# Borders between the stages of a four-stage attention kernel: order of the first loads and of the count openings

### Which function is being tuned?

```python
def reference(x, ...):                       # x (4, 2048, 256) f32
    xn = layernorm(x)                        # no scale, no shift
    q, k, v = (xn @ W.T + b for Wq, Wk, Wv)  # 16 heads of 16
    s = causal_softmax_attention(q, k, v) @ Wo.T + bo
    g = xn
    for l in range(2):                       # two local-attention layers
        h = shift_token(g)                   # half of the channels moved by one token
        q, k, v = split(h @ wqkv[l])         # 8 heads of 64, l2norm, scale, rotary
        g = g + window_attention(q, k, v, window=128) @ wo[l]
        h = layernorm(shift_token(g)) * lg[l] + lb[l]
        a, b = split(h @ w1[l] + b1[l])
        g = g + (a * gelu(b)) @ w2[l] + b2[l]
    return x + s * silu(g)
```

### Which lines change?

- `prepare`: SyncE loads the first tile of x ahead of everything and the second behind the weights. The split of the weights on DVE stands behind the norm of chunk 0. PE waits for the identity alone before the first transposition, and for the weights before the first projection. The row loads of ones move from ScalarE's queue to SyncE's.
- End of `prepare`: ScalarE issues the first half's 12 loads of group 0 in threes, in the turns of chunks 11 to 14, and the load of v with the fourth three. The second half's 12 loads are issued by SyncE at the start of `attend`. The last two rounds of the loop are unrolled for this.
- `attend`: SyncE's store of a split weight item stands first in a round, not behind the row and output stores.
- `layers`: SyncE issues the first x, then its rotary table, then the identity and the window mask; the counts are opened without a wait for these constants, and the two engines that use them wait at the first use. The waits ahead of the first layer's remaining weights are dropped.

```diff
@@ -86,7 +86,7 @@
-def staggered(eng, count, *stages):
+def staggered(eng, count, *stages, after=0):
@@ -99,7 +99,7 @@
     lead = last + last % 2
-    rounds = (count - lead) // 2
+    rounds = (count - lead) // 2 - after
     for n in range(lead):
@@ -116,18 +116,29 @@
+def load_rows(eng, G, h, i, early, parts_v):
+    v, b, hg = G % 2, G // NGROUP, G % NGROUP
+    cols = slice(h * SEQ // 2, (h + 1) * SEQ // 2)
+    side, j, f = i // (2 * NSTACK), i // 2 % NSTACK, i % 2
+    dst, pick, o = ((early["qs"], STACK_Q, 0), (early["ks"], STACK_K, NGROUP))[side]
+    row = f * HALF + j * A_HD
+    eng.dma_start(dst[row:row + A_HD, v, :, cols].bitcast(F32),
+                  parts_v[pick[j], f, :, hg + o, :, b, cols]).then_inc(early["loaded"][v][h].sem, 16)
+def load_v(eng, G, early, v_v):
+    v, b, hg = G % 2, G // NGROUP, G % NGROUP
+    eng.dma_start(early["v_in"][:, v], v_v[:, b, hg]).then_inc(early["v_loaded"][v].sem, 16)
 def load_group(eng, G, early, parts_v, v_v):
-    v, b, hg = G % 2, G // NGROUP, G % NGROUP
     for h in range(2):
-        cols = slice(h * SEQ // 2, (h + 1) * SEQ // 2)
-        for dst, pick, o in ((early["qs"], STACK_Q, 0), (early["ks"], STACK_K, NGROUP)):
-            for j, s in enumerate(pick):
-                for f in range(2):
-                    row = f * HALF + j * A_HD
-                    eng.dma_start(dst[row:row + A_HD, v, :, cols].bitcast(F32),
-                                  parts_v[s, f, :, hg + o, :, b, cols]).then_inc(early["loaded"][v][h].sem, 16)
-    eng.dma_start(early["v_in"][:, v], v_v[:, b, hg]).then_inc(early["v_loaded"][v].sem, 16)
+        for i in range(4 * NSTACK):
+            load_rows(eng, G, h, i, early, parts_v)
+    load_v(eng, G, early, v_v)
@@ -198,16 +211,24 @@
...
         def _(sp):
-            sp.dma_start(ident[:, :], ident_d).then_inc(consts, 16)
+            sp.dma_start(x_in[:, 0], x_v[:, 0]).then_inc(x_loaded[0].sem, 16)
+            sp.dma_start(ident[:, :], ident_d).then_inc(ident_in, 16)
             for j in range(3):
...
             sp.dma_start(bv_row[:, :], bv.partition_broadcast(P)).then_inc(consts, 16)
+            sp.dma_start(x_in[:, 1], x_v[:, 1]).then_inc(x_loaded[1].sem, 16)
             for t in x_stored + parts_stored + v_stored:
                 t.open(sp)
+            sp.wait_ge(ones_set, 1)
+            for i in range(8):
+                row = i // 4 * HALF + SROWS
+                sp.dma_start(ks[row:row + 1, i // 2 % 2, i % 2].bitcast(F32), ones[:, :]).then_inc(ones_in, 16)
             def load(n, u):
+                if isinstance(n, int) and n < 2:
+                    return
                 sp.wait_ge(xn_ready.sem, xn_ready.at(n - 2))
@@ -258,15 +279,8 @@
...
-            def one_row(i):
-                row = i // 4 * HALF + SROWS
-                act.dma_start(ks[row:row + 1, i // 2 % 2, i % 2].bitcast(F32), ones[:, :]).then_inc(ones_in, 16)
-            act.wait_ge(ones_set, 1)
             for i in range(8):
                 mask_rows(i)
-                one_row(i)
-            act.wait_ge(w_split, 5)
@@ -275,33 +289,46 @@
             def second(n, u):
+                act.wait_ge(w_split, 4)
                 act.wait_ge(qk_done.sem, qk_done.at(n))
...
                        .then_inc(qhi_ready.sem, 1)
-            staggered(act, NCHUNK, lambda n, u: None, first, second)
-            for u in range(2):
-                for t in (v_stored[u], parts_stored[u]):
-                    act.wait_ge(t.sem, t.at_turn(CPB - 2 + u, u))
-            load_group(act, 0, early, *group_views(qk_d, v_d))
+                if isinstance(n, int) and n >= EARLY_FROM:
+                    load_early(n - EARLY_FROM)
+            def load_early(turn):
+                if turn == 0:
+                    for u in range(2):
+                        for t in (v_stored[u], parts_stored[u]):
+                            act.wait_ge(t.sem, t.at_turn(CPB - 2 + u, u))
+                for i in range(3 * turn, min(3 * turn + 3, 4 * NSTACK)):
+                    load_rows(act, 0, 0, i, early, parts_v)
+                if turn == 3:
+                    load_v(act, 0, early, group_v)
+            EARLY_FROM = NCHUNK - 5
+            parts_v, group_v = group_views(qk_d, v_d)
+            staggered(act, NCHUNK, lambda n, u: None, first, second, after=2)
...
         def _(dve):
-            dve.wait_ge(consts, 96)
-            dve.tensor_scalar(w_raw[:, :, 0:DIM], w_raw[:, :, 0:DIM], A_SCALE, None, ALU.mult).then_inc(w_split, 1)
-            dve.wait_ge(w_split, 1)
-            dve.tensor_copy(w_hi[:, :, :], w_raw[:, :, :]).then_inc(w_split, 1)
-            dve.tensor_copy(bcol_s[:, 2:4], bcol[:, 2:4]).then_inc(w_split, 1)
-            dve.tensor_scalar(bcol_s[:, 0:2], bcol[:, 0:2], A_SCALE, None, ALU.mult).then_inc(w_split, 1)
-            dve.memset(gate[:, 0:1], 0.0).then_inc(w_split, 1)
-            dve.wait_ge(w_split, 5)
-            dve.tensor_tensor(out=w_lo[:, :, :], in0=w_raw[:, :, :], in1=w_hi[:, :, :].bitcast(F32),
-                              op=ALU.subtract).then_inc(w_split, 1)
-            dve.wait_ge(init, 1)
             for t in (xn_ready, qlo_ready, v_ready):
                 t.open(dve)
+            dve.memset(gate[:, 0:1], 0.0).then_inc(gate_set, 1)
+            dve.wait_ge(gate_set, 1)
+            def split_weights():
+                dve.wait_ge(consts, 80)
+                dve.tensor_scalar(w_raw[:, :, 0:DIM], w_raw[:, :, 0:DIM], A_SCALE, None, ALU.mult).then_inc(w_split, 1)
+                dve.wait_ge(w_split, 1)
+                dve.tensor_copy(w_hi[:, :, :], w_raw[:, :, :]).then_inc(w_split, 1)
+                dve.tensor_copy(bcol_s[:, 2:4], bcol[:, 2:4]).then_inc(w_split, 1)
+                dve.tensor_scalar(bcol_s[:, 0:2], bcol[:, 0:2], A_SCALE, None, ALU.mult).then_inc(w_split, 1)
+                dve.wait_ge(w_split, 4)
+                dve.tensor_tensor(out=w_lo[:, :, :], in0=w_raw[:, :, :], in1=w_hi[:, :, :].bitcast(F32),
+                                  op=ALU.subtract).then_inc(w_split, 1)
@@ -317,6 +344,8 @@
...
                                       ALU.subtract, ALU.mult).then_inc(xn_ready.sem, 1)
+                if isinstance(n, int) and n == 0:
+                    split_weights()
@@ -337,12 +366,11 @@
...
             dve.tensor_copy(masks[:, :, :, :], stage[:, :, :, :]).then_inc(w_split, 1)
-            dve.wait_ge(w_split, 7)
+            dve.wait_ge(w_split, 6)
...
         def _(pe):
-            pe.wait_ge(consts, 96)
-            pe.wait_ge(w_split, 6)
+            pe.wait_ge(ident_in, 16)
@@ -354,6 +382,7 @@
             def second(n, u):
+                pe.wait_ge(w_split, 5)
                 pe.wait_ge(lo_ready.sem, lo_ready.at(n))
@@ -569,8 +598,11 @@
...
         def _(sp):
+            for i in range(4 * NSTACK):
+                load_rows(sp, 0, 1, i, early, parts_v)
             for t in m_stored + o_stored + [parts_out]:
                 t.open(sp)
             def load(G, _):
@@ -632,8 +664,8 @@
             def around(do):
-                do("row_out", 1); do("out", -3); do("row_out", 2); do("out", -2); do("out", -1); do("load", 1)
-                do("row_out", 3); do("out", 0); do("item_out", -1); do("row_out", 4); do("keep", 0)
+                do("item_out", -1); do("row_out", 1); do("out", -3); do("row_out", 2); do("out", -2)
+                do("out", -1); do("load", 1); do("row_out", 3); do("out", 0); do("row_out", 4); do("keep", 0)
                 do("item_in", 1)
@@ -1055,8 +1087,6 @@
...
         def _(sp):
-            sp.dma_start(ident[:, :], ident_d).then_inc(consts, 16)
-            sp.dma_start(wmask[:, :, :], wmask_d).then_inc(consts, 16)
             x_stored.open(sp)
@@ -1076,17 +1106,25 @@
...
                                            ("w2", w2_hi, w2_lo, ("w2m_done",))):
-                    for u in used:
+                    for u in used if l else ():
                         sp.wait_ge(S[u].sem, S[u].at(B, 0))
...
             def fetch(B, l, b, c, more):
-                wait(sp, "x1_ready", B, (c - 1) * KT)
+                if B or c > 1:
+                    wait(sp, "x1_ready", B, (c - 1) * KT)
                 if l:
...
                 first = 0 if c else 1
+                if B == 0 and c == 0:
+                    sp.dma_start(xt[:, 0, :, 1:], x_v[:, 0, 0, :, 0:CHUNK]).then_inc(x_loaded[0].sem, 16)
+                    sp.dma_start(rot[:, 0].rearrange("p t a d -> p (t a d)"),
+                                 split_d["rot"][0, :, 0:TPC * 4 * HD]).then_inc(x_loaded[0].sem, 16)
+                    sp.dma_start(ident[:, :], ident_d).then_inc(consts, 16)
+                    sp.dma_start(wmask[:, :, :], wmask_d).then_inc(consts, 16)
+                    return
                 sp.dma_start(rot[:, c % 2].rearrange("p t a d -> p (t a d)"),
@@ -1392,7 +1430,6 @@
...
             dve.wait_ge(init, 4)
-            dve.wait_ge(consts, 32)
             for n in ("sum_ready", "ssm_ready", "qn_ready", "rt_ready", "r_ready", "ql_ready", "k_ready",
```

(9 more changed lines are left out.)

### Where does the old version spend its time?

One profiled execution on the slowest core, in us unless ns is written; L12 is line 12 of the kernel. 1 busy time (PEld: TensorE's weight loads), 2 busy tenths in 40 slices (PEclk: granted clock), 3 DMA queues, 4 the chain that ended last, 5 costly groups with the idle time before them and its releaser, 6 DMA issues. The chain is left out here.

```text
span 4460.3 us, 89967 instructions
## 1 busy us (share of the span) xinstructions
PE 4282.7 (96%) x31000; PEld 2871.7 (64%) x31000; DVE 3535.4 (79%) x8630; ACT 3260.9 (73%) x7769; POOL 1365.6 (31%) x1830
## 2 busy tenths in 40 slices
PE   7899999999999999799999999999999999999988
PEld 6644444444444443577777777777777777777767
DVE  7699889999988985777777777777777777777745
ACT  2267777777877778678778787877878778787853
POOL 3212222222222222433333333333333333333303
PEclk9889999999999999999999999999999999999989
DMA  8823343333443330200000000010100000000007
GB/s 286 295 43 62 71 102 71 77 56 57 77 76 59 80 63 28 82 15 20 25 20 25 20 25 15 20 53 25 70 15 20 25 20 25 20 25 15 20 19 297
DMA packets 177898, 269.89 MB, mean 61 GB/s; under 512 B 79024, under 2 KB 105264, under 8 KB 176688
## 3 DMA queue, kind: packets, MB, share of 16 engines
q1 hardware_dynamic: 173344, 260.27, 21.5%
q10 hardware_dynamic: 4112, 4.00, 0.4%
HBM read 158.25 MB, written 105.38 MB: 59 GB/s over the span
## 5 line engine op out<-in xcount | busy, mean ns | idle before, releaser
L731 ACT ACTIVATE a_pt<-a_ring 128x512 f32<-128x512 f32 (+3 forms) x2560 | 1168.6, 546 | 328.7 <-PE a_ring L848 319.2
L781 DVE TENSOR_REDUCE a_mx<-a_ring 128x1 f32<-128x512 f32 (+2 forms) x1904 | 1155.8, 666 | 81.8 <-PE a_ring L862 58.6
L1148 POOL TENSOR_TENSOR l_rn<-l_ssm,l_half 128x8 f32<-128x8 f32 x256 | 428.4, 1674 | 1222.4 <-DVE l_ssm L1407 1222.4
L862 PE MATMUL a_ring<-s_ks,s_qs 48*128 48x512 f32 (+3 forms) x2560 | 616.8, 429 | 27.6 <-PEq L136 16.6
L886 PE MATMUL a_ot<-a_pt,a_vt 128*32 128x512 f32 (+3 forms) x5120 | 606.3, 548 | 2.1 <-POOL a_pt L671 1.0
L848 PE MATMUL a_ring<-s_qs,s_ks 49*128 49x512 f32 (+3 forms) x2560 | 603.3, 438 | 1.7 <-DVE a_mx L781 0.2
L1237 ACT ACTIVATE l_pr<-l_pr,l_negm 128x256 f32<-128x256 f32 (+1 forms) x1024 | 503.1, 504 | 2.5 <-DVE l_negm L1459 2.1
L862 PEld LDWEIGHTS a_ring<-s_ks,s_qs 48*128 48x128 f32 x2560 | 298.0, 192 | 307.2 <-DVE a_mx L781 136.0
L848 PEld LDWEIGHTS a_ring<-s_qs,s_ks 49*128 49x128 f32 x2560 | 280.9, 187 | 318.4 <-DVE a_mx L781 112.1
L1253 ACT ACTIVATE l_pr<-l_pr,l_rden 128x256 f32<-128x256 f32 (+1 forms) x1024 | 455.9, 504 | 0.2 <-DVE l_rden L1467 0.2
L1155 POOL TENSOR_TENSOR l_work<-l_work,e_rot 128x512 f32<-128x512 f32 x256 | 343.9, 1344 | 220.9 <-DVE l_work L1415 220.8
(11 more groups left out here) (176 smaller groups left out, 8851.0 us busy)
## 6 DMA issues: line engine op xcount, KB each, us to landing
qk_d<-p_parts SPq DMA_DIRECT2D x16, 2048.0 KB, 10.3
s_qs<-qk_d SPq DMA_DIRECT2D x180, 128.0 KB, 6.5
s_ks<-qk_d SPq DMA_DIRECT2D x180, 128.0 KB, 9.5
e_rot<-rot_s SPq DMA_DIRECT2D x32, 512.0 KB, 3.9
x_d<-l_dx SPq DMA_DIRECT2D x32, 512.0 KB, 2.7
e_xt<-x_d SPq DMA_DIRECT2D x24, 513.0 KB, 4.9
p_x_in<-x SPq DMA_DIRECT2D x16, 512.0 KB, 9.1
x_d<-p_xt SPq DMA_DIRECT2D x16, 512.0 KB, 5.3
```

Source lines behind the costliest of these rows:

```text
L731: act.activation(pt[:, (g * STEPS + s) % NPT, 2 * piece + f, q0:CHUNK], bank("step", g, k, f)[:, q0:CHUNK], ACT.Exp).then_inc(exp_done.sem, 1)
L781: dve.tensor_reduce(mx[:, pr, f:f + 1, t, kc], ring[:, banks[f], 0:w], AX.X, ALU.max)\
L862: mm = pe.matmul(bank("unit", G, n, f)[:, 0:w], qs[rows, v, pr, q0:q0 + P], ks[rows, v, pr, kc * CHUNK:kc * CHUNK + w], start=True, stop=k ...
L1148: pool.tensor_tensor(out=rn[:, a * HEADS:(a + 1) * HEADS], in0=ssm[:, a * HEADS:(a + 1) * HEADS], in1=half[:, 0:HEADS], op=ALU.pow).then_i ...
```

### How fast was the old version?

| what | value |
|---|---|
| median of 3 runs | 4455.68 us (4454.51 to 4462.21) |
| profiled execution, its own time | 4462.02 us |
| span of its profile | 4460.3 us |
| busy over the span | PE 96%, DVE 79%, ACT 73%, POOL 31% |
| DVE's first norm begins | 13.94 us |
| weights' split on DVE, before it | 8.37 to 11.75 us |
| first projection on PE begins | 26.42 us |
| PE busy, 40 to 180 us | 137.6 of 140 us |
| DMA moved, 60 to 110 us | 385 GB/s, share 105.8% |
| last store of v of `prepare`, issue to landing | 12.1 us |
| DVE busy, 200 to 240 us | 39.9 of 40 us |
| the middle of `attend`: a group's split of one weight item on POOL | 784.93 to about 790.5 us |
| SyncE's next instructions there | 824.87 us (rows), 872.81 us (that item's store) |
| PE idle at the start of `layers` | 19.6 us |

### What did the forecast say?

PE was taken to pace the preparation and DVE the attention's first 40 us, so border savings reach the end whole: 5 + 2.5 + 6.5 = 14 us, giving 4441.5 us, between 4435 and 4449 us in 8 of 10 cases.

### Faster or slower?

The kernel needs nearly the same time, 0.32% less.

| | before | changed kernel |
|---|---|---|
| median of 20 runs each | 4464.50 us (4454.51 to 4475.99) | 4452.16 us (4439.40 to 4458.46) |
| ratio | 1 | 0.9968 (0.9961 to 0.9974) |
| span of the profile | 4460.3 us | 4449.5 us |

The ratio is worth 14.3 us (11.6 to 17.4) of 4464.5 us; the two medians lie 12.3 us apart, within that interval. The kernel before is not the 4455.68 us of its first three runs: over 20 it takes 4464.5 us.

The account below looks back on a forecast made before the run.

Parts of the forecast that it names:

- the base: Time of the unchanged kernel, 4455.68 us, from which the forecast took 14 us to reach 4441.5 us.
- what the borders save reaches the end whole: Whole kernel: PE paces the preparation, DVE the attention's first 40 us, so all 14 us should reach the end.
- Start, forecast 5 us: Start of the preparation: x loaded first, second norm at about 13.3 instead of 18.46 us, everything behind 5 us earlier.
- Border to the attention, forecast 2.5 us more: End of preparation: loads divided between the last chunks and behind the border; only 2.5 us counted, as early loads delay stores.
- ScalarE's row of loads ends the stage before: Before: attention starts at 195.01 us, 0.9 us after ScalarE's last load is issued; the last store holds until 192.3 us anyway.
- with the loads divided the stores end the stage: End of preparation: with half the loads among the last chunks and half behind the border, stores end the stage; 2.5 us.
- loads set among the chunks would delay stores: Last chunks of preparation: DMA engines nearly full, so early loads delay the stores; hence only 2.5 us counted there.
- Border to the layers, forecast 6.5 us: Attention to layers: item's store issued a round earlier, about 2 us, and x not behind the constants, 4.5 us.
- 2 us for the item's store: End of the attention: last item's store lands near 1782 us; issued a round earlier, the output store ends it, about 2 us sooner.
- 4.5 us for x behind the constants: Start of the layers: x no longer waits for the constants, 4.5 us.
- The way to the other side: Attention: item's store ahead holds SyncE, rows 1.5 us late in 15 groups, 22 us, about 4464 us; slower by over 0.2%: 0.04.
- a longer stretch at the lower clock: PE stays longer at its lower clock; named as a smaller risk, without a size or a chance of its own.

### Why the change gained 14 us, and why the forecast of the time missed

The kernel became faster by 14.3 us (11.6 to 17.4; ratio 0.9968). In the two profiles PE begins the attention 7.0 us earlier (188.00 instead of 195.01 us), through the earlier start and the shorter border together, and the gap between the attention's last output store and PE's first product of the layers is 7.2 us shorter (11.6 instead of 18.7 us): 14.2 us at the borders. The timed runs show the second part by itself, with a ratio of 0.9977. The first part by itself they don't show clear of noise.

**The step that failed: the base.** The forecast took 14 us from 4455.68 us, the median of three runs, and wrote "so 4441.5 us" (4441.7, rounded), with 4435 to 4449 us as the range. The saving was what was measured. The base was not: over 20 runs the unchanged kernel took 4464.5 us, between 4454.5 and 4476.0. Its first three runs lay at 4454.5, 4455.7 and 4462.2; two of them are faster than each of the 17 that followed. Its profiled execution took 4462.0. 4464.5 less 14.3 is about 4450; the changed kernel took 4452.2. The range of 14 us left almost nothing for an error of the base, though single runs of the kernel before lie 21 us apart. Whether the first three runs were low by chance or by the occasion isn't known.

**The saving was right in its sum, and partly by luck in its terms.** The forecast also said that what the borders save reaches the end whole. In the two profiles it doesn't: of 14.2 us at the borders 10.8 us are left at the end of the span. The attention took 1.9 us more (1585.0 instead of 1583.0 us from PE's first product to the last output store), and the first finished chunk of the layers kept 5.2 of the 7.2 us. Behind that chunk nothing more is lost: to the end all eight profiles take 2522.7 to 2524.9 us.

**Start, forecast 5 us.** x was to be loaded first, with the weights' split behind the first norm. In five profiles with this start the store of chunk 0 goes out at 33.6 to 34.9 us, in three without it at 38.8 to 40.1: means 34.2 and 39.6, 5.4 us. Alone, in two lots of runs, it gave ratios of 0.9993 and 0.9991, 3 and 4 us, whose intervals just reach 1. The term was about right; how much of it arrives at the end is bounded only loosely.

**Border to the attention, forecast 2.5 us more.** In the two profiles the start is worth 6.5 us at chunk 0, of which 2.1 us are lost among the later chunks, and the border gives 2.6 us, so that only 0.5 us of the 7.0 are the border's net. (On the page before, this border shows as eight tenths for PE in the second of the 40 slices.) Other executions give another split: two of the unchanged preparation began the attention at 195.01 and 196.47 us, two of the changed one at 188.00 and 187.51 us, 8.0 us apart on average, and 8.0 less 5.4 for the start is 2.6.

The forecast said that ScalarE's row of loads ends the stage before. In the profile before it does: the attention began 0.9 us behind the last load, at 195.01 us. But of four profiles with all 25 loads in that row, only two are so; in the other two PE began 1.1 us behind the landing of the last store, at 196.47 and 199.36 us. It said that with the loads divided the stores end the stage, and in the changed kernel PE began 1.1 us behind the landing of the last store. And it said that loads set among the chunks would delay stores on nearly full DMA engines: the median store of q and k took 14.4 us instead of 10.4, at a DMA share of 106%.

What does the work was not separated in the forecast. It is the second half's 12 loads behind the border: from the issue of the last store of v to PE's first product 12.1 to 12.8 us pass in the four profiles that have them there, and 14.8 to 23.9 us in the four that have them in ScalarE's row. With all loads of the first half behind the last chunk again, and only the second half's behind the border, the attention began at 187.61 us and the ratio was 0.9967. The loads among the chunks cost 0.6 and 1.6 us in two profiles, in stalls on older stores, and nothing shows that they return more. The move of the second half's loads alone, with the old start, had a ratio of 0.9998 (0.9989 to 1.0008), too small for the timed runs.

With 25 loads in one row, the landing of the last store varies: it took 12.1 and 15.4 us with the old start, and 12.4 and 22.8 us in two executions of one kernel with the new one; the last of these made the attention start at 199.36 us. With the second half's loads behind the border it took 10.2 to 11.1 us. A page of the Trainium skill, DMA: Bandwidth & Descriptors, in its section Queues, rings and completion order, says that each DMA engine serves the queues that have work in turn, a packet at a time. These traces agree in part: beside 25 loads of ScalarE's queue the store took 12.1 to 22.8 us, beside 13 it took 10.2 and 11.1. But it took 11.1 us in the changed kernel too, where that queue moved only 0.38 MB between 170 and 200 us, and the 12.4 and 22.8 us stand beside the same 3.67 MB. What made the landing so late in one execution is open.

**Border to the layers, forecast 6.5 us.** Two terms, 2 us for the item's store that the attention waited for at its end and 4.5 us for x behind the constants. The gap on PE went from 18.7 to 11.6 us, 7.1 to 7.2 us. With the item's store put back alone it was 3.3 us longer at the store's place, so that term was 3.3 us rather than 2 and the other about 3.9. This part alone had a ratio of 0.9977 (10.3 us, 6.3 to 14.7), the largest of the three and the only one that is clear by itself. At the first finished chunk of the layers 5.2 us of it still stand.

**The way to the other side, 4464 us,** was the item's store ahead of the rows in each group, 15 times 1.5 us. It did not come: in the kernel before the split of an item ended near 790 us and SyncE next acted at 824.87 us. With the item's store alone back in its old place the attention took 1586.6 us from PE's first product to the last output store, and 1585.0 us in the changed kernel, a difference within the spread of eight profiles, 1576.8 to 1587.5 us.

**The sum of the parts.** Alone they gave 3.6 us (start, mean of its two lots), 0.9 us (second half's loads) and 10.3 us (layers), 14.8 us together against 14.3 for all at once. That the two agree so well says little, since each has an interval of some 4 us to both sides, and the 10.3 us stand beside a gap that shrank by 7.1.

**Open.** The five profiles with the early start have an attention of 1584.9 to 1587.5 us, the three without it 1576.8 to 1583.5; the means lie 4.9 us apart. So most of the start's gain may be given back there. 2.9 us of the 4.9 stand ahead of the first output store, where PE's lower clock lasted longer in three of the five and in none of the three (the last section has it); the forecast had named a longer stretch at the lower clock as a small risk. Whether the start causes this, eight executions can't tell, and the timed runs can't tell 3 us from 5. How the gain in the border behaves in executions that weren't profiled isn't known either.

### What carries over to other kernels?

Read each border between stages on its own: what was the last thing that any engine's program waited for or issued, and is it needed there? Here the 12 loads that the attention needs later stood better behind the border, where they neither lengthen ScalarE's row nor run beside the stores that end the stage: the border took 12.1 to 12.8 us instead of 14.8 to 23.9 us in the profiles, though alone the move was too small for the timed runs. Among the busy chunks the loads gained nothing. Forecast the difference from the trace, and the time from a base with enough runs: three runs were 9 us off here, more than half of the effect. A range for the time needs the spread of the base in it as well as the doubt about the saving.

### What did the runs show of the hardware?

The granted clock of TensorE after an idle border comes back at different times in kernels with the same program behind it. In the changed kernel it went from 1.00 in 170 to 175 us to 0.50 in 180 to 185 us, while PE was idle for 15 us, and stayed at 0.50 from 200 to 240 us, though PE was busy for 39.2 of the 40 us. Windows of 5 us (length, busy us of PE, PE weight load, DVE, ACT and POOL with counts, clock, DMA share, GB/s), first of the changed kernel, then of the one with the loads behind the chunks, whose attention had begun 0.4 us earlier:

```profile
240.00:245.00 5.00, 5.00 (x25) 2.00 (x21) 3.69 (x7) 1.61 (x6) 1.49 (x6) 0.50 0.02 5
245.00:250.00 5.00, 4.82 (x34) 2.12 (x30) 4.39 (x8) 4.18 (x13) 2.18 (x8) 0.96 0.71 133
250.00:255.00 5.00, 4.97 (x44) 2.33 (x46) 4.56 (x7) 4.78 (x11) 0.00 (x0) 1.00 1.03 131
255.00:260.00 5.00, 5.00 (x46) 1.90 (x44) 4.55 (x9) 4.24 (x10) 1.00 (x4) 1.00 1.04 133
```
```profile
245.00:250.00 5.00, 5.00 (x30) 2.77 (x29) 3.69 (x6) 2.89 (x10) 2.20 (x8) 0.50 0.81 143
250.00:255.00 5.00, 5.00 (x32) 2.08 (x30) 3.46 (x6) 3.62 (x8) 0.00 (x0) 0.50 1.03 137
255.00:260.00 5.00, 5.00 (x26) 1.92 (x24) 2.83 (x6) 3.10 (x7) 0.00 (x0) 0.50 1.06 141
260.00:265.00 5.00, 5.00 (x42) 1.60 (x40) 3.97 (x8) 3.53 (x8) 1.05 (x4) 0.89 1.02 135
```

The clock is at its lower level (1.2 GHz, 0.50) until about 245 us in one and 260 us in the other. Between 200 and 240 us that costs little, as DVE is busy for 39.7 of the 40 us in both; behind it PE is busy nearly all the time and DVE for 2.8 to 3.7 of each 5 us while the clock is at 0.50. The first output store comes at 286.60 us in one and 291.50 us in the other, 5 us apart, about as much as the whole start gained; at the last output store 2.1 us of it are left (1772.96 and 1775.07 us).

All eight profiles fall into two lots. In five the clock is at its upper level by 255 us, and the first output store comes 98.1 to 98.9 us behind PE's first product. In three its mean between 255 and 260 us is still 0.50 to 0.70, and the store comes 103.0 to 103.9 us behind the first product. In one of the three, the slower execution of the start alone, the mean was 0.70 between 255 and 260 us and 0.50 again between 265 and 270 us, with PE busy for 5.0 of the 5 us.

The time of a run goes with its mean granted clock. Of the changed kernel's 20 runs, the seven at 0.975 took 4455.0 us on average, the nine at 0.976 4451.7 us, the one at 0.977 4447.1 us, the two at 0.978 4447.6 us and the one at 0.979 4439.4 us. The runs don't show which of the two follows from the other.
